# State passing of a Mamba-2 block: a scan over interleaved chunks and a reordering copy, or one multiply-add per head and chunk

**Profiler page.** The page is one execution under the profiler, slowest core; times in us unless marked ns, Lnnn a source line. Parts: engine busy times, 40 slices in busy tenths (PEclk is TensorE's granted clock), DMA queues, the critical chain, the costliest instruction groups (busy, mean ns, idle before and its releaser), DMA issues. The chain is left out here.

```text
span 269.8 us, 6198 instructions
## 1 busy us (share of the span) xinstructions
PE 254.5 (94%) x1992; PEld 224.3 (83%) x1992; DVE 223.4 (83%) x516; ACT 208.1 (77%) x414; POOL 115.8 (43%) x114
## 2 busy tenths in 40 slices
...
GB/s 177 395 145 4 0 0 4 2 0 0 11 149 5 108 129 2 0 2 0 38 125 112 126 2 0 6 173 64 0 2 193 45 4 2 39 0 42 39 4 117
DMA packets 10987, 15.29 MB, mean 57 GB/s; under 512 B 1515, under 2 KB 5708, under 8 KB 10956
## 3 DMA queue, kind: packets, MB, share of 16 engines
...
## 5 line engine op out<-in xcount | busy, mean ns | idle before, releaser
L1169 PE MATMUL attn_out<-values,pT 128*128 128x129 f32 x512 | 65.6, 275 | 0.1
L1169 PEld LDWEIGHTS attn_out<-values,pT 128*128 128x128 f32 x512 | 62.6, 191 | 3.6 <-issue 1.7
L986 DVE TENSOR_REDUCE neg_max<-scores 128x1 f32<-128x1024 f32 x32 | 39.0, 1219 | 16.1 <-PE scores L1169 16.0
L655 ACT ACTIVATE probs<-scores,neg_max 128x512 f32<-128x512 f32 x64 | 42.4, 684 | 9.1 <-DVE neg_max L986 9.0
L661 ACT ACTIVATE pT<-bank 128x512 f32<-128x512 f32 x64 | 37.6, 594 | 14.0 <-PE bank L1247 13.9
L1247 PE MATMUL bank<-ident,probs 128*128 128x128 f32 x256 | 37.7, 273 | 0.0
L1247 PEld LDWEIGHTS bank<-ident,probs 128*128 128x128 f32 x256 | 30.3, 141 | 4.5 <-issue 1.4
L1169 PE MATMUL scores<-h_hi,q_hi 128*128 128x512 f32 x64 | 31.7, 496 | 0.0
L567 POOL TENSOR_TENSOR ln_rstd<-ln_var,neg_half 128x4 f32<-128x4 f32 x8 | 11.3, 1412 | 45.5 <-DVE ln_var L1008 45.5
L1079 DVE TENSOR_TENSOR_SCAN L<-L,ident 128x512 f32<-128x512 f32 x24 | 30.4, 1274 | 0.0
L581 POOL TENSOR_TENSOR pre<-pre,th 128x512 f32<-128x512 f32 x16 | 22.6, 1410 | 15.1 <-ACT pre L687 8.2
...
## 6 DMA issues: line engine op xcount, KB each, us to landing
...
```

Source lines behind the costliest of these rows:

```text
L655: act.activation(probs[:, i % 2, half_of(h)], scores[:, half_of(h)], ACT.Exp, bias=neg_max[:, i:i + 1]).then_inc(exp_done.sem, 1)
L986: V.tensor_reduce(neg_max[:, n:n + 1], scores[:, :], AX.X, ALU.max, negate=True).then_inc(max_ready.sem, 1)
L1169: return T.matmul(o, w, v, start=start, stop=stop)
```

**Old kernel.**

| | before |
|---|---|
| time, median of 3 runs | 271.27 us (271.21 to 273.44) |
| the profiled execution: its time / its span | 272.0 us / 269.8 us |
| TensorE matmul (PE) busy | 254.5 us, 94% |
| VectorE (DVE) busy | 223.4 us, 83% |
| ScalarE (ACT) busy | 208.1 us, 77% |
| GpSimd (POOL) busy | 115.8 us, 43% |
| mean granted TensorE clock | 0.993 |

**Reference program.**

```python
D_STATE, HEADDIM, NHEADS = 64, 32, 4                 # x: (4, 128, 32, 32)
A = -jnp.exp(A_log)
def step(state, inp):                                # once per token
    dt_t, x_t, B_t, C_t = inp
    dA = jnp.exp(dt_t * A)                           # one factor per head
    state = state * dA[:, :, None, None] + (dt_t[:, :, None] * x_t)[..., None] * B_t[:, None, None, :]
    y_t = jnp.einsum('bhpn,bn->bhp', state, C_t)
    return (state, y_t)
```

**Change tried.** The scan over interleaved chunks (one `tensor_tensor_scan` of 128x512 per half) is replaced by one `scalar_tensor_tensor` of 128x32 for each head and chunk, 12 per half, with the chunk's decay as a per-partition scalar; half 0 has one 128x128 copy more for its first chunk. The results are written into `stateT` straight away, and the step `stc` is gone. `U` writes its bank chunk after chunk instead of interleaved and no longer fetches the last state of half 0 through a matmul with the identity; `cd` writes 16 columns instead of 384. The list `ORDER` is another one throughout (1,283 steps before, 1,275 after); the end of it is shown. The counts of `consts_done` go down by one for the memset that is gone.

```diff
@@ -60,76 +60,75 @@
...
-L7d@3 silu1d l6d xend0d m3d SeA0c@0 U0d@2 st0d l7d c1d fin1b to_end1d hdn0c BT1d@3 bt1d xend1d G1d@1 SeB0c@2 m4d m5d
-stc0d U1d@4 m6d tha0c gated0c Dec1d@3 st1d store1b Yo0d@0 yo0d decay1d yo_dx0d stc1d gated1c Y0d@3 fin0c Yo1d@0 y0d
-m7d yo1d Y1d@3 g0d Out0d@1 yo_dx1d y1d sq0d o_raw0d g1d Ss0d@0 ms0d sq1d y_pow0d Out1d@1 Ss1d@4 ms1d y_pow1d o0d
-o_raw1d o1d Pl0d@0 fin1c Pl1d@4 pl0d pl1d SeA0d@2 store0c store1c hdn0d SeB0d@1 tha0d gated0d gated1d fin0d fin1d
...
+U0d@3 to_end1d st0d SeA0c@4 hdn0c BT1d@0 xend1d bt1d SeB0c@1 tha0c c1d gated0c U1d@0 st1d Yo0d@3 G1d@4 Y0d@1 yo0d
+Yo1d@2 yo_dx0d Dec1d@3 m4d y0d decay1d m5d m6d m7d g0d sq0d Y1d@1 yo1d Ss0d@0 Out0d@4 gated1c yo_dx1d y1d ms0d g1d
+sq1d y_pow0d Ss1d@3 o_raw0d o0d ms1d Out1d@1 fin1b y_pow1d Pl0d@3 fin0c o_raw1d Pl1d@2 fin1c store1b pl0d pl1d store0c
...
@@ -277,7 +276,7 @@
-        chunk_decay = sb("chunk_decay", [P, 2, HEADS, HEADDIM, QUAD])
+        chunk_decay = sb("chunk_decay", [P, 2, R])
...
@@ -287,7 +286,6 @@
-        scanned = sb("scanned", [P, 2, P, QUAD])
...
@@ -353,7 +351,7 @@
-        st_ready, stc_ready = signal("st_ready", 2), signal("stc_ready", 2)
+        st_ready, st_step = signal("st_ready", 2), signal("st_step", 5)
...
@@ -529,7 +527,6 @@
-            pool.memset(chunk_decay[:, :, :, :, :], 0.0).then_inc(consts_done.sem, 1)
...
@@ -749,11 +746,8 @@
 
                     bank = take(act, b, "Cum", n)
                     wait(act, st_ready, b - 1, n + 1)
-                    chunks = slice(1, QUAD) if n == 0 else slice(0, QUAD - 1)
-                    act.activation(chunk_decay[:, n, :, :, 1:QUAD],
-                                   bank[:, R:2 * R].rearrange("s (c h) -> s h c", h=HEADS)[:, :, chunks]
-                                   .unsqueeze(2).broadcast_to([P, HEADS, HEADDIM, QUAD - 1]),
-                                   ACT.Exp, scale=1.0 / A_SCALE).then_inc(cd_ready.sem, 1)
+                    act.activation(chunk_decay[:, n, :], bank[:, R:2 * R], ACT.Exp, scale=1.0 / A_SCALE
+                                   ).then_inc(cd_ready.sem, 1)
                 elif kind == "l" and not by_dma(b):
 
                     bank = take(act, b, "L", n)
...
@@ -775,12 +769,6 @@
                     act.activation(BT[:, QUAD * n:QUAD * n + chunks, STATE:P],
                                    bank[:, :].rearrange("p (c s) -> p c s", c=QUAD)[:, 0:chunks, 0:STATE], ACT.Copy
                                    ).then_inc(BT_ready.sem, 1)
-                elif kind == "stc":
-                    wait(act, st_ready, b, n + 1)
-                    wait(act, filled["Yo"], b - 1, n + 1)
-                    wait(act, filled["U"], b - 1, 2)
-                    act.activation(stateT[:, n, :, :], scanned[:, n, :, :].rearrange("s e c -> s c e"), ACT.Copy
-                                   ).then_inc(stc_ready.sem, 1)
                 elif kind == "sq":
                     wait_y2(act, b, n)
                     wait(act, filled["Ss"], b, n)
...
@@ -1097,10 +1085,23 @@
 
                     bank = take(dve, b, "U", n)
                     wait(dve, cd_ready, b, n + 1)
-                    wait(dve, stc_ready, b - 1, n + 1)
-                    V.tensor_tensor_scan(scanned[:, n, :, :].rearrange("s e c -> s (e c)"),
-                                         chunk_decay[:, n, :, :, :].rearrange("s h p c -> s (h p c)"),
-                                         bank[:, :], 0.0, ALU.mult, ALU.add).then_inc(st_ready.sem, 1)
+                    wait(dve, filled["Yo"], b - 1, 2)
+                    if n == 0:
+                        V.tensor_copy(stateT[:, 0, 0, :], bank[:, 0:P]).then_inc(st_step.sem, 1)
+                    for c in range(1, QUAD):
+                        if n == 1 and c == 1:
+                            wait(dve, st_ready, b, 1)
+                            prev = stateT[:, 0, PAD, :]
+                        else:
+                            wait(dve, st_step, b, c if n == 0 else 3 + c - 1)
+                            prev = stateT[:, n, c - 1, :]
+                        for h in range(HEADS):
+                            cols = slice(h * HEADDIM, (h + 1) * HEADDIM)
+                            r = HEADS * (c - n) + h
+                            last = V.scalar_tensor_tensor(stateT[:, n, c, cols], prev[:, cols], chunk_decay[:, n, r:r + 1],
+                                                          bank[:, c * P + h * HEADDIM:c * P + (h + 1) * HEADDIM],
+                                                          ALU.mult, ALU.add)
+                        last.then_inc(st_ready.sem if c == PAD else st_step.sem, 1)
                 elif kind == "yo":
                     part = slice(P, HALF) if n == 0 else half
                     bank = take(dve, b, "Yo", n)
...
@@ -1334,23 +1335,19 @@
                     wait(pe, xend_ready, b, n + 1)
                     wait(pe, BT_ready, b, n + 1)
                     pe.wait_ge(zeros_done.sem, 5)
-                    if n == 1:
-                        wait(pe, stc_ready, b, 1)
                     bank, done = fill(pe, b, "U", n)
-                    slots = bank[:, :].rearrange("s (e c) -> s c e", c=QUAD)
-                    if n == 1:
-                        mm(slots[:, 0, :], ident[:, :], stateT[:, 0, QUAD - 1, :])
                     for c in range(QUAD - n):
-                        last = mm(slots[:, c + n, :], BT[:, QUAD * n + c, :],
+                        last = mm(bank[:, tile(c + n)], BT[:, QUAD * n + c, :],
                                   xend[:, HEADS * (QUAD * n + c):HEADS * (QUAD * n + c + 1), :]
                                   .rearrange("p a b -> p (a b)"))
                     last.then_inc(done, 1)
                 elif kind == "Yo":
-                    wait(pe, stc_ready, b, n + 1)
+                    wait(pe, st_ready, b, n + 1)
                     wait(pe, bc_ready, b, n + 1)
                     bank, done = fill(pe, b, "Yo", n)
                     for c in range(1 - n, QUAD):
-                        last = mm(bank[:, tile(c)], stateT[:, n, c - 1 + n, :], BC[:, tile(QUAD * n + c)])
+                        state = stateT[:, 0, c - 1 + QUAD * n, :] if c + QUAD * n <= QUAD else stateT[:, 1, c, :]
+                        last = mm(bank[:, tile(c)], state, BC[:, tile(QUAD * n + c)])
                     last.then_inc(done, 1)
                 elif kind == "Y":
                     wait(pe, M_ready, b, QUAD * (n + 1))

```

More of the change, by code:

```diff
@@ L62 @@
 ORDER = """
[L63 to L117, removed]
@@ L118 @@
-conv_bc1d SeA0b@3 conv_x0d xdt1c pT13d sp1d hdn0b inv5d to_end1c xend1c SeB0b@0 tha0b term1d sp2d max7d exp14d G1c@3
-U1c@2 sp3d res5d sp4d dd1c sp5d T14d@0 sp6d gated0b m4c conv_bc2d term2d st1c exp15d m5c sp7d y0c sp8d PV12d PV13d
-T15d@1 store1a inv6d pT14d stc1c res6d conv_bc3d stats5d g0c th_bc0d Yo1c@2 PV14d m6c term_x0d pT15d conv_x1d term_x1d
-silu0d m7c yo1c PV15d inv7d sq0c Cum0d@0 res7d term_x2d InZ0d@1 stats6d dec0d dA0d conv_x2d stats7d ln_ve1d Ss0c@4
-yo_dx1c cd0d ln_pow1d Y1c@0 c0d dA_rows0d gated1b zv0d y1c BT0d@3 zt0d DAT0d@1 u_tok1d ms0c bt0d Out0c@2 conv_x3d
@@ L123 @@
-UT1d@4 th_x0d dA_T0d Dec0d@0 L0d@3 xs0d fin0b u1d Dt1d@1 decay0d l0d dt_x1d y_pow0c o0c sp_exp1d g1c os0c sp9d sp10d
-L1d@0 sp11d l1d InBC1d@3 sp12d InZ1d@4 sq1c raw_bc1d sp13d InX1d@0 sp14d L2d@2 sp15d gate0d zv1d XsT0d@1 zt1d sp16d
-gate1d Ss1c@4 raw_x1d conv_x4d xdt0d sp17d conv_x5d conv_bc4d l2d ms1c L3d@3 Cum1d@1 dec1d dA1d conv_x6d dA_rows1d
-term3d DAT1d@4 l3d Out1c@0 Pl0c@3 y_pow1c conv_x7d dA_T1d th_x1d xs1d L4d@2 G0d@4 conv_bc5d pl0c term4d L5d@3 o1c
-term5d to_end0d conv_bc6d l4d m0d os1c store0b cd1d XsT1d@0 Pl1c@2 m1d xdt1d m2d conv_bc7d pl1c l5d th_bc1d L6d@1
@@ L128 @@
-L7d@3 silu1d l6d xend0d m3d SeA0c@0 U0d@2 st0d l7d c1d fin1b to_end1d hdn0c BT1d@3 bt1d xend1d G1d@1 SeB0c@2 m4d m5d
-stc0d U1d@4 m6d tha0c gated0c Dec1d@3 st1d store1b Yo0d@0 yo0d decay1d yo_dx0d stc1d gated1c Y0d@3 fin0c Yo1d@0 y0d
-m7d yo1d Y1d@3 g0d Out0d@1 yo_dx1d y1d sq0d o_raw0d g1d Ss0d@0 ms0d sq1d y_pow0d Out1d@1 Ss1d@4 ms1d y_pow1d o0d
-o_raw1d o1d Pl0d@0 fin1c Pl1d@4 pl0d pl1d SeA0d@2 store0c store1c hdn0d SeB0d@1 tha0d gated0d gated1d fin0d fin1d
-store0d store1d
+masks0 warm3 gn_stats0 gn_mm10@0 gn_dev0 kq_mm@2 gn_mm20 gn_ve0 kq_ev gn_pow0 warm5 gn_aff0 h0a h1a h_hi0a h_hi1a
@@ new lines @@
+h_lo0a vp_mm@1 h_lo1a Q0a@3 q_hi0a vp_ev q_lo0a win_s xob0a Q1a@2 V0a@0 S0a S1a V1a@3 v0a max0a v1a gn_bs1 exp0a
+win_mm@0 alog T0a@1 S2a exp1a pT0a S3a T1a@3 q_hi1a pT1a masks1 PV0a max1a PV1a win_ev exp2a T2a@4 exp3a gn_bs2 pT2a
+S4a S5a inv0a res0a max2a T3a@4 gn_bs3 PV2a pT3a exp4a exp5a PV3a inv1a gn_stats1 S6a T4a@1 S7a T5a@3 res1a max3a pT4a
+gn_mm11@4 pT5a stats0a PV4a PV5a stats1a gn_dev1 exp6a exp7a T6a@1 q_lo1a pT6a S8a inv2a res2a S9a stats2a T7a@0 max4a
+pT7a PV6a PV7a gn_mm21 exp8a exp9a inv3a S10a res3a T8a@3 stats3a pT8a T9a@2 ln_ve0a S11a PV8a gn_ve1 ln_pow0a max5a
@@ new lines @@
```

(60 more changed lines are left out.)

7 lines of the change are left out of this document (4 added, 3 removed).

**After the run.** The edit cost 1.4% of the run time.

| | before | after |
|---|---|---|
| time, median | 271.24 us (271.21 to 273.44) | 275.95 us (274.40 to 276.08) |
| the profiled execution: its time / its span | 272.0 / 269.8 us | 276.08 / 274.1 us |
| PE busy | 254.5 us | 257.4 us |
| DVE busy | 223.4 us | 227.0 us |
| ACT busy | 208.1 us | 198.1 us |

The changed kernel takes 1.014 times as long, 95% interval 1.0078 to 1.0202: slower by 4.7 us in the medians.

The account below looks back on a forecast made before the run. The prediction took TensorE to set the pace from 105 to 255 us, with VectorE having 6.5 us to spare. 271.3 + 3 (VectorE's added work) - 2.2 (TensorE's removed matmuls) = 272 us, range 266.5 to 277.5.

Parts of the forecast that it names:

- the small operations: VectorE's state steps: a chunk's four multiply-adds take 0.73 us, 18.8 us in all against the scans' 9.7.
- the step that failed: From 105 to 255 us: VectorE's idle 6.5 us take most of its added 9 us, leaving about +3 us.
- TensorE's saving: Where TensorE sets the pace: eight fp32 identity matmuls of 0.275 us removed, 2.2 us off the time.
- The end of the kernel: End stretch: a half's state takes about 2.3 us on VectorE alone, same latency; second half stops waiting for first.

**Why the prediction was right on the small operations and short on the total.**

**What the small operations cost: right.** The prediction put a chunk's four multiply-adds at 0.73 us and the state steps at 18.8 us in place of the scans' 9.7. Measured: 0.73 us and 18.5 us. Part of this is luck. The 0.16 us for an operation behind another was read from four 128x1 operations taken to run one behind another; only three of them do, in 0.48 us, which is 0.13 us each for the second and third. For 128x32 it came out at 0.16. Timeline of the kernel before:

```profile
42.75 0.48 DVE L920 SCALAR_TENSOR_TENSOR gn_bias<-gn_minus_mean,gn_scale,vec 128x1 f32<-128x1 f32 x3
```

**The main cause, and the step that failed.** The prediction said that TensorE sets the pace, that VectorE's 6.5 idle us between 105 and 255 us would take most of the added 9 us, and that some 3 us would be left on the path. They took little. With the new code under the old order of steps the kernel took 282.56 us, 11.2 more than before, for 11.7 us more of VectorE's busy time. VectorE's time is passed on nearly one to one, and it is the main cause of the slowdown. With one multiply-add per chunk in place of four (the first head's decay for all heads, the other decays left out), under the new order, its busy time fell by 7.9 us and the kernel's time by 7.6, from 275.95 to 268.38 us; some 1.2 us of the 7.6 are the clock, told below. Under the old order the same edit took 6.8 us from VectorE's busy time and 6.9 from the kernel's, at full clock.

The windows view from 105 us to the first `U` of the last image shows how much idle time was used; VectorE's busy time is the third of the engines. In order: the kernel before, the new code under the old order, the kernel after, one operation per chunk under the new order.

```profile
105.00:246.42 141.42, 139.51 (x1161) 121.92 (x1160) 135.11 (x298) 122.00 (x251) 78.82 (x59) 1.00 0.14 45
105.00:254.73 149.73, 140.67 (x1151) 121.07 (x1149) 145.08 (x367) 113.77 (x243) 78.19 (x59) 1.00 0.14 42
105.00:246.95 141.95, 138.81 (x1139) 119.94 (x1138) 135.11 (x362) 112.53 (x241) 68.94 (x57) 1.00 0.15 45
105.00:242.46 137.46, 136.12 (x1139) 119.74 (x1138) 129.01 (x308) 111.52 (x241) 69.39 (x57) 1.00 0.15 46
```

VectorE is idle there for 6.3 us before and for 4.7 with the new code under the old order: it was given 10 us more to do, and only 1.7 us of it went into idle time. Over the whole span its idle time, span less busy time, tells the same story:

| kernel | span | DVE busy | DVE idle | time, median |
|---|---|---|---|---|
| before | 269.8 | 223.4 | 46.4 | 271.2 |
| after | 274.1 | 227.0 | 47.1 | 275.95 |
| new code, old order | 280.5 | 235.1 | 45.4 | 282.6 |
| one operation per chunk, new order | 266.2 | 219.1 | 47.1 | 268.4 |
| one operation per chunk, old order | 273.5 | 228.3 | 45.2 | 275.7 |
| old code, new order | 276.8 | 218.7 | 58.1 | 280.7 |

In five of six kernels the idle time lies between 45 and 47 us, mostly ahead of 105 us (31.6 us before) and behind the last `Y` (5.8 us before, to its last instruction), where the state steps add nothing to do; what is added in between lengthens the span. The sixth is the old code in an order that wasn't made for its copies. That TensorE was busy for 146.6 of 150 us did not make it the only pace-setter; a fuller VectorE stretched its stretch too (with the new code under the old order TensorE was busy for 140.9 of the same 150 us). Nor is TensorE's busy time a fixed amount of work: the last two rows above have the same 1,139 matmul records, busy for 138.8 us and 136.1. But TensorE isn't out of it either: with one operation per chunk it is idle for 1.3 us of that stretch and VectorE for 8.5, so there TensorE is the fuller engine again, and of the 6.1 us less for VectorE the stretch gave back 4.5.

The runs with one operation per chunk shorten two things at once, VectorE's load and the chain of chunks that TensorE waits for. No run changes one alone. But in the trace of the new code under the old order TensorE's idle time put down to the states is one wait of 1.5 us, so the chain itself can't explain 11.2 us.

**What softened the cost: not foreseen.** From 282.6 to 275.95 us, 6.6 us, came back through the new order of the steps, and the profile shows it in VectorE's busy time: 235.1 to 227.0 us, with the same instructions. Some of its instructions last longer when GpSimd is at work. Timeline of the kernel before: a copy of 16 columns, which takes 0.16 us elsewhere, takes 1.18 us and ends at 243.46, 0.03 us after GpSimd's (241.96 + 1.47 = 243.43).

```profile
241.96 1.47 POOL L581 TENSOR_TENSOR pre<-pre,x_all 128x512 f32<-128x512 f32 x1 [0.21 <-ACT x_all L694]
...
242.28 1.18 DVE L1088 COPY to_end<-L 128x16 f32<-128x16 f32 x1
```

The same in the kernel after, with 144.70 and 144.72 us for the two ends:

```profile
143.41 1.29 POOL L591 TENSOR_TENSOR xs<-y,gate 128x512 f32<-128x512 f32 x1
...
143.81 0.91 DVE L1005 SCALAR_TENSOR_TENSOR dta<-dtx 128x16 f32<-128x16 f32 x1
```

The Trainium skill, in SBUF — State Buffer, section "Who interferes with whom", says that a VectorE instruction with two SBUF inputs (`dta` reads `dtx` twice) contends with a GpSimd instruction that reads SBUF, that one in a 2-port mode (a copy can be) contends with GpSimd as well, and that whoever issues first keeps the shared ports while the other is blocked. Both pairs above agree: GpSimd's instruction began first, and VectorE's ended 0.03 and 0.02 us behind it. Taking every VectorE instruction that exceeds the lower quartile of its form by over 0.4 us and adding up the excess, the traces give 7.9 us before (10 instructions), 4.9 us after (7), 11.2 us for the new code under the old order (12), and 4.7 and 13.3 us for one operation per chunk under the new and the old order. (Only instructions that the timeline lists singly are counted, so these sums are estimates.) So the code alone added 8.8 us of work and some 3 us of such waits, and the new order took about 6 us of waits away. The run with one operation per chunk under the old order bears this out: its state steps take 9.5 us, no more than the scans, and yet VectorE is busy for 4.9 us more than before and the kernel takes 4.4 us more; the excess by the count above is 5.4 us larger. No run changed GpSimd's work alone: that the waits make up the order's gain is read from the traces, not tried.

**TensorE's saving: mis-sized.** The prediction took 2.2 us for eight matmuls with the identity at 275 ns. One fp32 matmul call is recorded as two instructions that overlap: with 20 matmuls of the same shape put ahead of the last `Y`, the trace had 40 records more, in 4.63 us, so a call costs 0.23 us. The change took out four calls, one per image, about 0.9 us by this estimate. As TensorE didn't set the pace alone, they could not simply be subtracted.

**The end of the kernel: half right.** The prediction had about 2.3 us of VectorE for a half's state, as long as scan and copy together; it was 2.24 us, and 2.57 with the copy of the first chunk. But it counted latency only. VectorE is also the full engine there (busy for 9.1 of 9.3 us before, 10.6 of 10.7 after), and had 2.3 us more to do for the two halves: from the last image's first `U` to its last `Y` it became 10.7 us instead of 9.3.

**The clock: not foreseen.** TensorE, waiting 2.70 us for VectorE ahead of that last Y, lost its full clock: it was busy for 0.99 and then 0.30 of two stretches of 2 us, and then ran at 0.50, 1.2 GHz, until 264 us. With ten more matmuls in that wait the clock stayed at 1.00, from that `Y` to the end of the last VectorE instruction it was 12.1 us instead of 13.8, and the kernel took 274.75 us, 1.2 us less in the median. The Trainium skill, TensorE: Matmul & The Clock Gate, section "Part 1: The HAM clock gate", says that "the default state is throttled, and activity releases the throttle"; the trace agrees with that in both directions: the clock fell behind the two stretches with little work, and was back at 1.00 at 264 us, behind three stretches of 2 us in which TensorE was busy throughout. The kernel before isn't free of such a loss: 3 of 14 further executions took 273.6 to 274.3 us at a mean clock of 0.982 or 0.983, the others 271.2 to 272.0 us at 0.988 to 0.993. Their traces aren't kept, so where the clock fell in them stays open.

The sum by what was measured: the code under the old order 11.2 us (of it VectorE 8.8 us of work and about 3 us of waits for GpSimd, less about 0.9 us by which these don't add up); the new order -6.6 us, which holds the 1.2 us that the clock costs; together +4.6, against 4.7 measured. Seen along the two profiled executions, 4.3 us apart in span: 0.5 us lies ahead of the last image's first `U`, 1.5 us from there to the last `Y`, and 2.2 us behind it, of which the clock is some 1.7.

The predicted 272 us was near no change, 4 us too low. That the 275.95 us lie within its range of 266.5 to 277.5 is partly luck: VectorE's added time came through nearly whole instead of by a third, and the new order of steps, which stood in no term of the sum, took 6.6 us back.
